# Gated cross attention and a mixture of experts on eight cores: weighted sums of two duos in a row, a table of bank pairs, and one fill per weight buffer

## Chip, cores and metric

One Trainium2 chip. All eight cores run the same program, each on 4 of the 32 batches. The metric is the device time of the slowest core, in microseconds, as the median of several runs.

## What is computed

```python
x = x + tanh(g_xattn) * xattn(layernorm(x), ctx)          # x, ctx: 32 x 64 x 256
x = x + tanh(g_ffn) * ffn(layernorm(x))

# xattn: 8 heads of 64, for each batch
q = Wq @ x;  k, v = split(Wkv @ ctx)                      # channels 64, positions 256
out = softmax(q^T k) @ v^T                                # 256 x 256 scores per head
return Wout @ out + bout

# ffn: 2048 tokens of 256, 8 routed experts (top 2 by softmax score) and a shared one
h_e = (silu(x @ w1_e.T) * (x @ w3_e.T)) @ w2_e.T          # inner size 128
return sum over the two best e of score_e * h_e + h_shared
```

## The kernel before

Each core holds 4 batches as two token pairs of 128 tokens. All products that matter are made with a high and a low part: an operand is copied to the rounded type float32r (high, on ScalarE), the rest (low) is subtracted from it on VectorE or GpSimd, and three matmuls (high high, low high, high low) replace one.

**Folded weights.** Wk and Wq of a head are multiplied once (`key_projections`, from `wqk_s`, in two parts), Wv and Wout as well (`value_projections`, from `wvo_s`). So keys are projected context, and scores are the normalised x against those keys.

**The units of attention.** A half (index m or n, 8 of them, `HALVES`) is four heads of one batch, a duo (d, 16 of them, `DUOS`) two heads. TensorE fills pairs of PSUM banks (two banks of 2 KB), and each use has a letter:
- G(m), `keys`: 6 matmuls, keys of a half. ScalarE copies `kh` (`keys_high`), VectorE subtracts `kl` (`keys_low`).
- S(s), `hi_scores`: 2 matmuls, rough scores for half the rows of a half. VectorE reduces them to row maxima (`maxima`, 128x1024 elements). Two S make one half.
- M(m), `max_rows`: 4 small matmuls that turn the maxima. ScalarE copies them to `mx` (`max_in`).
- P(d), `duo_scores`: 12 matmuls of exact scores, then 2 that subtract the maxima with `sel`. ScalarE takes the exponential into `ex` (`expo`).
- V(b), `values`: 6 matmuls. ScalarE copies them to `u` (`values_out`).
- W(d), `weighted`: 32 small matmuls (128 rows by 64 columns of the array, where the other products take 64 rows by 128) of `ex` with `u`, whose last column of ones gives the denominators. They go to the two banks `pa_banks`, in groups of three heads, or single heads in the last batch. VectorE divides (`denominators`, `divide`, `divide_and_add`, called by `normalized`), GpSimd adds heads (`add_first_heads`, `add_last_heads`).
- Y(0), X(0), R(0): for the first token pair, turned sums, turned tokens and the router's logits (`route`).

**Order.** Every engine's order is written out by hand in a loop over turns n from -2 to 8. On TensorE (L582 to L600): P(2n), S(2n+3), G(n+2), W(2n-1), P(2n+1), then Y, X or R in turns 5, 6, 7, V in odd turns, S(2n+4), W(2n), M(n+1). `RING` lists the uses in that order, and use number k takes bank pair k modulo 3; `ring` waits till the reader of the use three before has finished. Ahead of some first uses `keep_busy` issues dummy matmuls of zeros, counted in `BUSY`: 15 at the start, 3 ahead of G0, 4 ahead of S0, 4 ahead of V0, 2 ahead of M0, and 4 later ahead of the last token turn.

**Weights of the experts.** Nine matrices of 384 KB (`w_raw`), in three buffers. SP (L347 to L362) issues the first three behind the context's loads, then the residual `xr`, and each later one when GpSimd has split the one three before (`wl_done`). ScalarE copies the high part in turns 0 to 6 (`weights_high`), GpSimd subtracts the low part (`weights_low`, L1061).

**Loads.** SP issues `wqk` in two parts, ScalarE's queue `xc_s` of batch 0 (x and context in one) and `kst` (`small`: identity, selectors, gates, router weights). When `xc_s` of batch 0 is in, SP issues `wvo`, `xc_s` of batch 1 and of batches 2 and 3.

**After the last turn.** TensorE computes h(e), the hidden products of experts 0 to 3 for the first token pair (`hidden_by_tokens(e, 0)`), turns the last sums (`turn_sums`, L518), and waits for the normalised tokens of the second pair. Their path: VectorE's `residual(1)` (x1, statistics, `mvt` at L881), GpSimd's `token_rstd(1)` (`vet` L1087, `rstdt` L1089), VectorE's `token_norm` (L887), TensorE's turn (L525). On GpSimd `token_rstd(1)` stands behind `weights_low(7)` and `weights_low(8)`. After it come routing and the nine experts.

## Time and profile before

| | us |
|---|---|
| median of 3 runs | 90.95 (89.89 to 91.43) |
| the profiled execution | 91.6 |
| its span, slowest core | 89.6 (cores 86.4 to 89.6) |
| TensorE busy | 81.7, 91% of the span |
| VectorE, ScalarE, GpSimd busy | 63.2, 49.4, 45.5 |

The profile follows one execution. The span runs from the first to the last instruction of the slowest core (core 6), and some 2 us of the execution's time lie outside it. Rows of a timeline begin with start and duration in us, then the engine, the line, and output<-inputs; in brackets stands how long the engine was idle before it and who released it.

### The profile page before, as it was taken

How to read it: one execution, taken by the hardware profiler on the slowest of the kernel's cores; microseconds unless marked ns; L12 is line 12 of the kernel's file. 1: busy time of each engine (PE TensorE's matmuls, PEld its weight loads, DVE VectorE, ACT ScalarE, POOL GpSimd, SP SyncE). 2: the span in 40 equal slices, each digit the busy share in tenths (PEclk: the TensorE clock that was granted, in tenths of full speed). 3: DMA queues.
4: the chain of work that ended last, by engine and by line, in shares of the span. 5: the costliest groups of instructions: out<-in, count | busy, mean ns of one | idle time of the engine just before them, and what ended most of it. 6: DMA issues, size and time to landing. Idle time of an engine off the chain costs nothing.

```text
span 89.6 us, 2797 instructions; the slowest of 8 cores (86.4 to 89.6 us)
## 1 busy us (share of the span) xinstructions
PE 81.7 (91%) x1138; PEld 67.3 (75%) x1138; DVE 63.2 (71%) x153; ACT 49.4 (55%) x88; POOL 45.5 (51%) x62
## 2 busy tenths in 40 slices
PE   6837999979999999999999999999899999999940
PEld 3325483759878888799887888889769899999930
DVE  2004479699869976699858994757635998676990
ACT  2303436793977768779677676647023635638520
POOL 3006920630966989059890379905930003475760
PEclk9999999999999999999999999999999999999996
DMA  0763999800006032500244000600000000000003
GB/s 0 145 131 26 166 166 414 349 3 0 7 0 176 7 75 104 158 25 0 39 144 160 27 0 4 183 0 0 7 0 0 0 0 0 0 0 7 0 0 117
DMA packets 2748, 5.92 MB, mean 66 GB/s; under 512 B 304, under 2 KB 944, under 8 KB 2736
## 3 DMA queue, kind: packets, MB, share of 16 engines
q1 hardware_dynamic: 2448, 5.38, 21.0%
q10 hardware_dynamic: 288, 0.37, 2.3%
q8 instruction: 9, 0.15, 0.7%
q14 instruction: 3, 0.02, 0.1%
HBM read 5.48 MB, written 0.26 MB: 64 GB/s over the span
## 4 chain that ended last, share of the span: by engine, by line
PE 73%; DVE 8%; DMA 7%; issue 4%; ACT 3%; POOL 2%; SPq 0%; ACTq 0%; DVEq 0%
PE pa_banks L509 18%; PE ring_banks L478 13%; DMA wqk_s<-in_wqk 7%; PE ring_banks L451 5%; PE ring_banks L485 4%; PE ring_banks L435 4%; PE ring_banks L423 3%; PE ring_banks L373 2%; PE ring_banks L569 2%; PE ring_banks L546 2%; PE ring_banks L572 2%; PE ring_banks L570 2%; DVE x L968 2%; DVE acc L853 2%; PE ring_banks L547 2%
## 5 line engine op out<-in xcount | busy, mean ns | idle before, releaser
L825 DVE TENSOR_REDUCE nmax<-ring_banks 128x4 fp32r<-128x1024 f32 x16 | 19.5, 1218 | 4.7 <-PE ring_banks L451 4.7
L678 ACT ACTIVATE ex<-ring_banks 128x1024 f32<-128x1024 f32 x16 | 16.4, 1026 | 9.6 <-PE ring_banks L485 9.5
L1061 POOL TENSOR_TENSOR w_lo<-w_raw,w_hi 128x768 fp32r<-128x768 f32 x9 | 16.5, 1839 | 3.2 <-ACT w_hi L690 3.2
L509 PEld LDWEIGHTS pa_banks<-u,ex 128*64 128x64 f32 x480 | 15.2, 138 | 3.4 <-issue 2.7
L509 PE MATMUL pa_banks<-u,ex 128*64 128x65 f32 x480 | 17.3, 225 | 0.0
L1131 POOL TENSOR_TENSOR x<-x,ys 128x256 f32<-128x256 f32 x8 | 5.9, 740 | 9.9 <-ACT ys L756 9.5
L1051 POOL TENSOR_TENSOR cl<-xc_s,ch 128x256 fp32r<-128x256 f32 x4 | 2.9, 737 | 15.4 <-ACT ch L643 15.4
L478 PE MATMUL ring_banks<-xh,kh 64*128 64x256 f32 x64 | 7.9, 326 | 0.3 <-ACT ex L678 0.3
L451 PE MATMUL ring_banks<-kh,xh 64*128 64x512 f32 x32 | 7.5, 465 | 0.4 <-DVE nmax L825 0.3
L690 ACT ACTIVATE w_hi<-w_raw 128x768 fp32r<-128x768 f32 x9 | 7.5, 844 | 0.0
L373 PE MATMUL ring_banks<-zeros 128*1 128x256 f32 x28 | 6.2, 382 | 1.0 <-POOL zeros L1035 0.9
L478 PE MATMUL ring_banks<-xh,kl 64*128 64x256 f32 x64 | 6.4, 279 | 0.0
L478 PE MATMUL ring_banks<-xl,kh 64*128 64x256 f32 x64 | 6.4, 277 | 0.0
L742 ACT ACTIVATE th<-ring_banks 128x256 f32<-128x256 f32 x9 | 3.4, 383 | 5.3 <-PE ring_banks L572 3.6
L485 PE MATMUL ring_banks<-mx,sel 64*128 64x512 f32 x32 | 6.3, 391 | 0.0
L816 DVE TENSOR_TENSOR kl<-ring_banks,kh 128x512 fp32r<-128x512 f32 x8 | 5.5, 684 | 1.0 <-ACT kh L660 0.8
L660 ACT ACTIVATE kh<-ring_banks 128x512 fp32r<-128x512 f32 x8 | 4.7, 593 | 1.8 <-PE ring_banks L423 1.8
L478 PEld LDWEIGHTS ring_banks<-xh,kh 64*128 64x128 f32 x64 | 4.8, 186 | 0.9 <-ACT ex L678 0.5
L569 PE MATMUL ring_banks<-xth,w_hi 128*128 128x256 f32 x20 | 5.4, 294 | 0.0
L947 DVE SCALAR_TENSOR_TENSOR hs<-th,ring_banks 128x256 f32<-128x256 f32 x9 | 3.7, 411 | 2.2 <-ACT th L742 2.2
L788 DVE BATCH_NORM_STATS2 bn<-xc_s 128x6 f32<-128x256 f32 x4 | 1.6, 418 | 5.2 <-DMA xc_s<-in_xc 5.2
L570 PE MATMUL ring_banks<-xth,w_lo 128*128 128x256 f32 x20 | 5.2, 282 | 0.0
(135 smaller groups left out, 198.6 us busy)
## 6 DMA issues: line engine op xcount, KB each, us to landing
w_raw<-in_w_all SPq DMA_DIRECT2D x9, 384.0 KB, 3.4
xc_s<-in_xc SPq DMA_DIRECT2D x1, 512.0 KB, 7.5
xc_s<-in_xc ACTq DMA_DIRECT2D x1, 256.0 KB, 5.9
...
wvo_s<-in_wvo SPq DMA_DIRECT2D x1, 256.0 KB, 4.2
xc_s<-in_xc SPq DMA_DIRECT2D x1, 256.0 KB, 6.7
xr<-in_xres SPq DMA_DIRECT2D x1, 256.0 KB, 8.5
...
```

Of the source, the lines that this page charges most:

```text
L373: pe.matmul(banks[0:1, 0, 0:N], zeros[:, :], zeros[:, :].broadcast_to([P, N]), start=True, stop=True)
L451: mm = pe.matmul(banks[:, g, :], xh[b][rows, P * ib:P * ib + P], kh[m % 3][rows, :, :].rearrange("r p j -> r (p j)"), start=True, stop=True)
L478: pe.matmul(banks[:, g, N * jb:N * jb + N], w[m % 3][rows, p, P * jb:P * jb + P], moving[b][rows, :], start=(step == 0 and jb == 0), stop= ...
L485: mm = pe.matmul(banks[:, g, :].rearrange("j (b i) -> j b i", i=N), sel[rows, p, :], mx[m % 2][rows, :].unsqueeze(1).broadcast_to([C, JB, ...
L509: mm = pe.matmul(units[q:q + C, JB * heads.index(h) + ib, :], ex[d % 4][:, g, jb, P * ib + q:P * ib + q + C], u[b % 2][:, jb, h, :], start ...
L569: pe.matmul(bank_, w1_of(w_hi[e], m, db), xth[:, db, :], start=(db == 0), stop=False)
L570: pe.matmul(bank_, w1_of(w_lo[e], m, db), xth[:, db, :], start=False, stop=False)
L678: act.activation(ex[d % 4][:, :, :, :].rearrange("j g b i -> j g (b i)"), ring_of("P", d), ACT.Exp).then_inc(exp_done, 1)
L690: act.activation(w_hi[e][:, :], w_raw[e % len(w_raw)][:, :], ACT.Copy).then_inc(wh_done, 1)
L825: dve.tensor_reduce(columns, ring_of("S", s).rearrange("i g (p j) -> i g p j", j=N), AX.X, ALU.max, negate=True).then_inc(max_done, 1)
L1061: pool.tensor_tensor(w_lo[e][:, :], w_raw[e % len(w_raw)][:, :], w_hi[e][:, :].bitcast(F32), ALU.subtract).then_inc(wl_done, 1)
L1131: pool.tensor_tensor(x1[:, 1, :], x1[:, 1, :], ys[e % 2][:, :], ALU.add).then_inc(y2_done[1], 1)
```

## The change

- **Turns.** The loop covers turns 1 to 7 only. What came before is written out singly in an order of its own (opening): the value projections go behind G1, the products of P(0) and P(2) are issued ahead of M(0) and M(1) (`duo_products`), V(0) and S(2) go behind P(0). In turns 2 to 6 TensorE's order becomes P(2n), G, S, W(2n-1), W(2n), M, V, Y, S, P(2n+1). In turn 7 X(0) stands ahead of P(15), and W(14) and W(15) follow the turns. R(0) goes; `route(0)` is computed behind h(3), and one copy takes both logits. Y and X move one turn later.
- **Bank pairs.** `uses_in` gives each use its pair (scores, maxima, keys change with the turn), `HEAD` gives the opening's. `EARLIER` finds the previous use of the same pair, for which `ring` waits. The last batch has head groups of two, two and four single heads, and the wait for a free sums bank asks for the group two before.
- **Weights.** Nine buffers. SP waits for the context of batches 2 and 3, then issues each fill when the one before has landed. `SPLIT_IN` gives the turn in which each is split.
- **Loads.** x and context of batch 0 are separate transfers, `kst` moves to SP, behind the context of batch 0.
- **Dummies.** 18 at the start, none ahead of V0 and M0.
- **Other engines.** Their orders follow. `cl` and `xn` of batch 0 are made by VectorE, `cl(0)` behind `ml(0)`; `xn` of batch 1 by GpSimd. `context_high(1)` on ScalarE stands ahead of `expo(0)`. `turned_high(0)` and `turned_low(0)` become one instruction each, `turned(0)` stands behind the last exponential, ahead of `weights_high(7)`.

```diff
-BUSY = {"start": 15, "products": 3, "keys": 4, "weights": 4, "values": 2, "tokens": 4}
+BUSY = {"start": 18, "products": 3, "keys": 4, "weights": 0, "values": 0, "tokens": 4}
 G_BUFS = LAG + 1
+SPLIT_IN = {1: [0], 2: [1], 3: [2], 4: [3], 5: [4, 5], 6: [6], 7: []}
+AT_ONCE = 1
...
+LAST_GROUPS = [(0, 1), (2, 3), (4,), (5,), (6,), (7,)]
 NG = len(GROUPS)
+LAST_BANKS = NG * LAST + len(LAST_GROUPS) - 2
+RING_PAIRS = 3
...
+    scores, maxima, keys = -n % RING_PAIRS, (1 - n) % RING_PAIRS, (2 - n) % RING_PAIRS
+    other = [("V", (n + 1) // 2, keys)] if n % 2 else [("Y", 0, keys)] if n == HALVES - 2 else []
+    if n == 1:
+        uses = [("S", 2 * n + 3, maxima), ("G", n + 2, keys), ("P", 2 * n + 1, scores), *other, ("S", 2 * n + 4, maxima), ("M", n + 1, scores)]
+    elif n == HALVES - 1:
+        uses = [("P", 2 * n, scores), ("X", 0, maxima), ("P", 2 * n + 1, scores)]
+    else:
+        uses = [("P", 2 * n, scores), ("G", n + 2, keys), ("S", 2 * n + 3, maxima), ("M", n + 1, maxima if n == HALVES - 2 else scores if other else keys)]
+        uses += [*other, ("S", 2 * n + 4, maxima), ("P", 2 * n + 1, scores)]
+    many = {"P": DUOS, "S": 2 * HALVES, "G": HALVES, "V": B, "M": HALVES, "Y": 1, "X": 1}
+    return [((use, i), pair) for use, i, pair in uses if i < many[use] and (use, i) not in HEAD]
...
+HEAD = {("G", 0): 0, ("S", 0): 1, ("S", 1): 2, ("G", 1): 0, ("M", 0): 2, ("P", 0): 1, ("V", 0): 2, ("S", 2): 0, ("P", 1): 1,
+        ("S", 3): 2, ("G", 2): 0, ("M", 1): 1, ("S", 4): 1, ("P", 2): 2}
+PAIRS_USED = [*HEAD.items()] + [use for n in TURNS for use in uses_in(n)]
+RING, PAIR_OF = [[used[k] for used in PAIRS_USED] for k in range(2)]
 RING_AT = {use: n for n, use in enumerate(RING)}
-RING_PAIRS = 3
+EARLIER = [max((m for m in range(n) if PAIR_OF[m] == PAIR_OF[n]), default=None) for n in range(len(RING))]
...
+        w_raw = [sb(f"w_raw{e}", [P, W_COLS]) for e in range(EXPERTS)]
...
-            return ring_banks[:, RING_AT[use, i] % RING_PAIRS, :, :]
+            return ring_banks[:, PAIR_OF[RING_AT[use, i]], :, :]
...
-            def load_weights(e):
-                need(sp, wl_done, e - len(w_raw) + 1)
-                sp.dma_start(w_raw[e % len(w_raw)][:, :], w_all[e, :, :]).then_inc(w_in[e % len(w_raw)], 16)
             for i in range(2):
                 sp.dma_start(wqk_s[:, 2 * i:2 * i + 2, :], wqk[:, 2 * i:2 * i + 2, :]).then_inc(wqk_in[i], 16)
-            sp.wait_ge(xc0_in, 16)
+            sp.wait_ge(c0_in, 16)
+            sp.dma_start(kst[:, :], small).then_inc(small_in, 16)
             sp.dma_start(wvo_s[:, :, :], wvo).then_inc(wvo_in, 16)
             sp.dma_start(xc_s[:, 1, :, :], xc[:, 1, :, :]).then_inc(xc1_in, 16)
             sp.dma_start(xc_s[:, 2:B, :, :], xc[:, 2:B, :, :]).then_inc(xc_in, 16)
-            for e in range(len(w_raw)):
-                load_weights(e)
-            sp.dma_start(xr[:, :, :], xres).then_inc(xr_in, 16)
-            for e in range(len(w_raw), EXPERTS):
-                load_weights(e)
+            sp.wait_ge(xc_in, 16)
+            for e in range(EXPERTS):
+                if e == 2:
+                    sp.dma_start(xr[:, :, :], xres).then_inc(xr_in, 16)
+                if e >= AT_ONCE:
+                    sp.wait_ge(w_in[e - AT_ONCE], 16)
+                sp.dma_start(w_raw[e][:, :], w_all[e, :, :]).then_inc(w_in[e], 16)
...
-                if turn >= RING_PAIRS:
-                    last, j = RING[turn - RING_PAIRS]
+                if EARLIER[turn] is not None:
+                    last, j = RING[EARLIER[turn]]
...
-                if d == DUOS - 1:
-                    pe.wait_ge(lg_done, 1)
...
-                    if h == heads[0] and m < NG * LAST + HEADS - 2:
-                        need(pe, norm_done, m - 1)
+                    if h == heads[0] and 2 <= m < LAST_BANKS:
+                        pe.wait_ge(norm_done, normed(m - 2))
...
+            ring("G", 0)
+            ring("S", 0)
+            ring("S", 1)
+            ring("G", 1)
+            value_projections()
+            pe.wait_ge(max_done, 1)
+            duo_products(ring_of("P", 0), 0)
+            ring("M", 0)
+            ring("P", 0)
+            ring("V", 0)
+            ring("S", 2)
+            ring("P", 1)
+            ring("S", 3)
+            ring("G", 2)
+            weighted(0)
+            ring("M", 1)
+            pe.wait_ge(max_done, 4)
+            duo_products(ring_of("P", 2), 2)
+            ring("S", 4)
+            ring("P", 2)
             for n in TURNS:
-                ring("P", 2 * n)
-                ring("S", 2 * (n + 1) + 1)
+                if n > 1:
+                    ring("P", 2 * n)
+                if n == 1:
+                    ring("S", 2 * n + 3)
+                    weighted(1)
+                    ring("G", n + 2)
+                    ring("P", 2 * n + 1)
+                    ring("V", 1)
+                    ring("S", 2 * n + 4)
+                    weighted(2)
+                    ring("M", n + 1)
+                    continue
                 ring("G", n + 2)
+                ring("S", 2 * n + 3)
                 weighted(2 * n - 1)
-                ring("P", 2 * n + 1)
-                if n == HALVES - 3:
-                    ring("Y", 0)
-                if n == HALVES - 2:
-                    ring("X", 0)
-                if n == HALVES - 1:
-                    ring("R", 0)
+                if n < HALVES - 1:
+                    weighted(2 * n)
+                ring("M", n + 1)
                 if n % 2:
                     ring("V", (n + 1) // 2)
-                ring("S", 2 * (n + 2))
-                if n == -2:
-                    value_projections()
-                weighted(2 * n)
-                ring("M", n + 1)
+                if n == HALVES - 2:
+                    ring("Y", 0)
+                if n == HALVES - 1:
+                    ring("X", 0)
+                ring("S", 2 * n + 4)
+                ring("P", 2 * n + 1)
+            weighted(DUOS - 2)
+            weighted(DUOS - 1)
             hidden_by_tokens(0, 0)
             turn_sums(None, PAIRS - 1).then_inc(ring_filled, 1)
             for e in range(1, EARLY):
                 hidden_by_tokens(e, 0)
+            route(0)
             keep_busy(BUSY["tokens"], pa_banks)
...
-            act.dma_start(xc_s[:, 0, :, :], xc[:, 0, :, :]).then_inc(xc0_in, 16)
-            act.dma_start(kst[:, :], small).then_inc(small_in, 16)
+            act.dma_start(xc_s[:, 0, 0, :], xc[:, 0, 0, :]).then_inc(x0_in, 16)
+            act.dma_start(xc_s[:, 0, 1, :], xc[:, 0, 1, :]).then_inc(c0_in, 16)
             key_weights_high(0)
             context_high(0)
             key_weights_high(1)
+            keys_high(0)
+            act.wait_ge(small_in, 16)
+            act.activation(sel[:, :, :], kst[:, K_SEL:K_SEL + 2].unsqueeze(2).broadcast_to([P, 2, P]), ACT.Copy).then_inc(sel_done, 1)
+            keys_high(1)
+            value_weights_high()
+            max_in(0)
+            context_high(1)
+            expo(0)
+            values_out(0)
+            expo(1)
+            keys_high(2)
+            max_in(1)
+            act.activation(tg[:, :], kst[:, K_GATE:K_GATE + 2], ACT.Tanh).then_inc(tanh_done, 1)
             for n in TURNS:
                 expo(2 * n)
                 keys_high(n + 2)
-                if n == -2:
-                    act.wait_ge(small_in, 16)
-                    act.activation(sel[:, :, :], kst[:, K_SEL:K_SEL + 2].unsqueeze(2).broadcast_to([P, 2, P]), ACT.Copy).then_inc(sel_done, 1)
-                    value_weights_high()
-                if 0 <= n < HALVES - 1:
-                    weights_high(n)
-                expo(2 * n + 1)
+                if n % 2 and (n + 3) // 2 < B:
+                    context_high((n + 3) // 2)
+                if n == 1:
+                    expo(2 * n + 1)
+                    values_out(1)
+                    max_in(n + 1)
+                    weights_high(0)
+                    continue
+                for e in SPLIT_IN[n]:
+                    weights_high(e)
+                max_in(n + 1)
                 if n % 2:
                     values_out((n + 1) // 2)
-                    if (n + 3) // 2 < B:
-                        context_high((n + 3) // 2)
-                if n == HALVES - 2:
+                if n == HALVES - 1:
                     turned_high(0)
-                max_in(n + 1)
-                if n == HALVES - 2:
-                    turned(0)
-                if n == 0:
-                    act.activation(tg[:, :], kst[:, K_GATE:K_GATE + 2], ACT.Tanh).then_inc(tanh_done, 1)
+                expo(2 * n + 1)
+            turned(0)
...
+            dve.wait_ge(ch_done, 1)
+            dve.tensor_tensor(cl[0][:, :], xc_s[:, 0, 1, :], ch[0][:, :].bitcast(F32), ALU.subtract).then_inc(cl_done, 1)
             key_weights_low(1)
             norm_high(0)
+            norm_full(0)
+            keys_low(0)
+            maxima(0)
+            maxima(1)
+            value_weights_low()
+            keys_low(1)
+            stats(1)
+            aggregate(1)
+            maxima(2)
+            norm_high(1)
+            maxima(3)
+            keys_low(2)
+            maxima(4)
...
+                maxima(2 * n + 3)
                 keys_low(n + 2)
-                normalized(2 * n - 1)
-                if n == -1:
-                    stats(1)
-                    aggregate(1)
-                if n == HALVES - 3:
-                    residual(0)
-                if n == HALVES - 2:
-                    turned_low(0)
-                if n == HALVES - 1:
-                    logits_out(0)
-                maxima(2 * (n + 2))
-                normalized(2 * n)
-                if n % 2 and (n + 3) // 2 < B:
-                    norm_high((n + 3) // 2)
-                    norm_full((n + 3) // 2)
-                if n == 0:
+                if n == 1:
+                    normalized(1)
+                    maxima(2 * n + 4)
+                    normalized(2)
                     for b in range(2, B):
                         stats(b)
                     for b in range(2, B):
                         aggregate(b)
+                    continue
+                if n == 2:
+                    norm_high(2)
+                    norm_full(2)
+                if n == HALVES - 1:
+                    token_norm(0)
+                normalized(2 * n - 1)
+                if n == HALVES - 2:
+                    residual(0)
+                if n < HALVES - 1:
+                    normalized(2 * n)
+                if n == HALVES - 1:
+                    turned_low(0)
+                maxima(2 * n + 4)
+                if n == 3:
+                    norm_high(B - 1)
+                    norm_full(B - 1)
+                if n == 4:
                     dve.wait_ge(tanh_done, 1)
                     dve.tensor_tensor(tgb[:, :], tg[:, 0:1], kst[:, K_BO:K_BO + 1], ALU.mult).then_inc(tg_done, 1)
                     dve.tensor_scalar(hgf[:, :], tg[:, 1:2], 0.5, None, ALU.mult).then_inc(tg_done, 1)
                     dve.wait_ge(tg_done, 2)
                     dve.tensor_copy(comb[:, :, 0], hgf[:, :].broadcast_to([P, PAIRS])).then_inc(tg_done, 1)
+            normalized(DUOS - 2)
+            normalized(DUOS - 1)
...
+                if n == 5:
+                    residual_x()
+                if n % 2 and (n + 3) // 2 < B:
+                    context_low((n + 3) // 2)
+                if n % 2 == 0 and n // 2 + 1 < B:
+                    x_low(n // 2 + 1)
+                if n == 1:
                     rstd_of(slice(2, B), 3)
-                    residual_x()
-                if n > 0 and n % 2 and (n + 3) // 2 < B:
-                    context_low((n + 3) // 2)
-                if n == HALVES - 3:
+                if n == HALVES - 2:
+                    add_last_heads(n // 2 - 1)
                     token_rstd(0)
-                if n > 0 and n % 2 and n < 2 * LAST:
+                for e in SPLIT_IN[n]:
+                    weights_low(e)
+                if n % 2 and n < HALVES - 1:
                     add_first_heads(n // 2)
-                if n > 0 and n % 2 == 0 and n <= 2 * LAST:
+                if n % 2 == 0 and n < HALVES - 2:
                     add_last_heads(n // 2 - 1)
-                    if n // 2 + 1 < B:
-                        x_low(n // 2 + 1)
-                if 0 <= n < EXPERTS:
-                    weights_low(n)
+            weights_low(LATE)
+            weights_low(EXPERTS - 1)
```

## Rows read from the trace of the kernel before

**Rows 1.** The head of the page: span and number of instructions.

```profile
span 89.6 us, 2797 instructions; the slowest of 8 cores (86.4 to 89.6 us)
```

**Rows 2.** View of the cores: span and mean granted TensorE clock of core 3.

```profile
core 3: 86.4 us, clock 0.999
```

**Rows 3.** Core 6 by stage: length, busy PE, PEld, DVE, ACT, POOL, clock, DMA.

```profile
22.50:61.00 38.50, 38.50 (x732) 32.48 (x730) 30.07 (x60) 27.84 (x40) 25.98 (x28) 1.00 0.21 64
```

**Rows 4.** Timeline of core 6, the opening, to the third exponential.

```profile
1.15 0.46 ACTq L708 DMA_DIRECT2D kst<-in_small  x1
...
6.00 0.69 PE L381 MATMUL ring_banks<-wqk_s 64*64 64x64 f32 x8 [1.77 <-DMA wqk_s<-in_wqk]
...
6.68 0.43 DVE L788 BATCH_NORM_STATS2 bn<-xc_s 128x6 f32<-128x256 f32 x1 [5.22 <-DMA xc_s<-in_xc]
...
11.13 1.13 PE L391 MATMUL pa_banks<-wvo_s 64*64 64x64 f32 x32
...
12.77 0.28 PE L423 MATMUL ring_banks<-ch,mh 64*128 64x256 f32 x2
...
17.13 1.03 ACT L678 ACTIVATE ex<-ring_banks 128x1024 f32<-128x1024 f32 x1 [0.65 <-PE ring_banks L485]
...
22.56 1.02 ACT L678 ACTIVATE ex<-ring_banks 128x1024 f32<-128x1024 f32 x1 [0.56 <-PE ring_banks L485]
```

**Rows 5.** Timeline of core 3: first product with weights, first exponential.

```profile
4.66 0.45 PE L381 MATMUL ring_banks<-wqk_s 64*64 64x64 f32 x8 [0.42 <-DMA wqk_s<-in_wqk]
...
13.98 1.02 ACT L678 ACTIVATE ex<-ring_banks 128x1024 f32<-128x1024 f32 x1 [0.65 <-PE ring_banks L485]
```

**Rows 6.** DMA issues of core 6: number, KB each, median us from issue to landing.

```profile
w_raw<-in_w_all SPq DMA_DIRECT2D x9, 384.0 KB, 3.4
...
wvo_s<-in_wvo SPq DMA_DIRECT2D x1, 256.0 KB, 4.2
xc_s<-in_xc SPq DMA_DIRECT2D x1, 256.0 KB, 6.7
...
kst<-in_small ACTq DMA_DIRECT2D x1, 106.5 KB, 6.2
```

**Rows 7.** Timeline of TensorE on core 6: G, W and P in turn 3.

```profile
34.19 0.28 PE L423 MATMUL ring_banks<-ch,ml 64*128 64x256 f32 x2
34.31 0.28 PE L423 MATMUL ring_banks<-cl,mh 64*128 64x256 f32 x2
34.51 1.15 PE L509 MATMUL pa_banks<-u,ex 128*64 128x65 f32 x32
35.60 0.50 PE L478 MATMUL ring_banks<-xh,kh 64*128 64x256 f32 x4
35.94 0.40 PE L478 MATMUL ring_banks<-xh,kl 64*128 64x256 f32 x4
36.17 0.40 PE L478 MATMUL ring_banks<-xl,kh 64*128 64x256 f32 x4
```

**Rows 8.** Groups of instructions on core 6: busy, mean ns, idle before.

```profile
L825 DVE TENSOR_REDUCE nmax<-ring_banks 128x4 fp32r<-128x1024 f32 x16 | 19.5, 1218 | 4.7 <-PE ring_banks L451 4.7
...
L705 ACT ACTIVATE xt<-ring_banks 128x256 f32<-128x256 f32 x1 | 0.4, 371 | 0.0
```

**Rows 9.** Timeline of core 6, end of the attention part.

```profile
59.57 0.61 PE L535 MATMUL ring_banks<-kst,xt 128*128 128x8 f32 x4
60.11 1.15 PE L509 MATMUL pa_banks<-u,ex 128*64 128x65 f32 x32
61.09 1.10 PE L509 MATMUL ring_banks<-u,ex 128*64 128x65 f32 x32
...
61.51 3.63 POOL L1061 TENSOR_TENSOR w_lo<-w_raw,w_hi 128x768 fp32r<-128x768 f32 x2 [3.18 <-ACT w_hi L690]
...
64.86 0.18 DVE L881 BATCH_NORM_AGGREGATE mvt<-bn6t 128x2 f32<-128x6 f32 x1
...
65.12 0.19 POOL L1087 TENSOR_TENSOR vet<-mvt,eps 128x1 f32<-128x1 f32 x1
```

135 lines of the change are left out of this document (65 added, 70 removed).

## The prediction

> **What bounds it now.** I read the page, the cores, the busy time by stage, the opening on two cores, the steady turns, and the end of the attention part. The profiled execution took 91.6 us around a span of 89.6 [rows 1], so 2.0 us lie outside the span, which I keep. From 22.5 to 61 us TensorE is busy for all of 38.5 us while VectorE has 30.1, ScalarE 27.8 and GpSimd 26.0 [rows 3]: there only less TensorE time helps, and each other engine has 8 us of slack. In the opening the bound is a chain: weights land, keys, maxima, first exponential. Cores differ only there: core 3 starts its first exponential at 13.98 and ends at 86.4, core 6, the slowest, at 17.13 and 89.6 [rows 1, 2, 4, 5]; the rest is 72.4 and 72.5 us. So whatever the slowest core gains before its first exponential it keeps, and later gains count on all cores. All sums below are for core 6.
>
> **Opening, before the first exponential.** Before, TensorE runs S0, the value projections (start 11.13, 1.13 long), S1, G1 (first of three steps at 12.77, the last done at about 13.2), then V0 and S2, and only then M0 and P0 [rows 4]. The change puts P0's products and M0 straight behind the value projections, and V0 and S2 behind P0.
> - Arrivals. 618.5 KB (wqk, xc of batch 0, `small`) landed by 1.15 + 6.2 = 7.35 us [rows 4, 6]; I take the start of the flow as 2.7, which makes about 133 KB per us. `small` (106.5 KB) leaves this load: at most 0.8 us earlier, at least 0; I take 0.5. The two halves of xc matter only through ch and cl. cl and the full copy of batch 0 move to VectorE, which waits there for data anyway (BN_STATS, its first work on data, is at 6.68 [rows 4]) and so hides them.
> - G1 then ends at 13.2 - 1.1 (value projections gone from before it) - 0.5 = 11.6.
> - wvo, issued when xc is in, landed at 6.68 + 4.2 = 10.9 [rows 4, 6]. It is now issued behind `small` on SP: 0.4 for the extra issue, 0.8 for its bytes, less 0.2: 11.9. This is the next thing late. xc of batch 1 (issued 0.4 behind wvo, 6.7 us to landing, so about 13.8) is moved by the same 0.8, but the weight fills of all cores no longer compete, since SP now waits for xc first; I call that even. It is used by ScalarE only after M0's copy.
> - Value projections 11.9 to 12.5 if TensorE is at 2.4 GHz, to 13.0 if at 1.2. P0's products take three steps, 0.34 + 0.23 + 0.23 = 0.8 [rows 7]: 13.5. M0 0.15: 13.65; its maxima are ready, as S0 ends where the value projections began, at 11.13 - 0.5 = 10.7 with its latency, and two reductions of 1.22 [rows 8] give 13.1. Copy 0.4 with its latencies 0.5, last term 0.4: first exponential at 14.6. Because two cold steps and a late xc can each add some tenths, I take 14.8. Gain 2.3, bounds 1.4 and 3.1.
> - From there to exponential 2 it took 22.56 - 17.13 = 5.43 [rows 4]. Now VectorE is the chain: maxima 2 starts when S2 is done at about 15.8, then xh of batch 1 (0.4) and maxima 3: 15.9 + 1.2 + 0.4 + 1.2 = 18.7; M1, its copy, S4 and the last term of P2 make 1.6: 20.3, which is 5.5. Loss 0.1. Opening in all: 2.2.
>
> **Bank pairs by turn.** The fixed rotation of three pairs becomes a table. I followed each pair through the turns. In turn 1, V1 takes the pair of G3 and waits for kl of half 3, which VectorE computes behind maxima 5. Carried on by the same sums, maxima 5 ends at 22.8, kh at 22.9, kl at 23.65, and TensorE is there at 23.4. A wait of 0.3, once. In the later turns the closest call is W(2n), which needs the exponential of P(2n), just made: exponentials of 1.03 one behind the other end 2.25 us after P(2n) starts, and TensorE gets there at P 1.03, G 0.35, S 0.24, W 1.1 = 2.7. Slack 0.45, so nothing. Banks for the group sums: what W needs freed was divided a turn earlier. Loss 0.3, bounds 0 and 2.4 (0.4 in each of six turns).
>
> **Two duos behind one another.** A weighted sum alone between other matmuls costs a changeover on both sides: the step before it is 0.20 instead of 0.12; it is 1.09 long to the next product's start, where one followed by another is 61.09 - 60.11 = 0.98; the first step after it is 0.34 instead of 0.23 [rows 7, 9]. That is 0.08 + 0.11 + 0.11 = 0.30. Turns 2 to 6 lose one such pair of changeovers each: 5 x 0.30 = 1.5 gained. Bounds 0.5 (if the changeover only moves to the other side of the pair) and 1.5. I take 1.45.
>
> **Weights.** Nine buffers, filled in a chain from about 15 us on. One fill takes 3.4 us [rows 6], so nine take 31 and the last is in at 46, xr with them; weight 6 is split after 50 and the last two after 60. Hidden; without that cover each late fill would cost up to 3.4. The Trainium skill (DMA: Bandwidth & Descriptors, Rules for kernel authors) says the opposite of this change, to move 1 MiB or more at once. By its Anatomy of one DMA a fill of 384 KB alone would be 2.0 + 0.9 = 2.9 us, an estimate, so nine are 26 us and still early: the trace's 3.4 us and the page give the same end.
>
> **End of attention.** R0 (0.54, 59.57 to 60.11) goes from before W14 to where TensorE waits for tokens, and X0 moves from turn 6 to 7 at no cost. But GpSimd decides here. It splits weights 7 and 8 from 61.51 to 65.14 and only then starts vet at 65.12; the statistics were ready at 65.04, so it was already level [rows 9]. Count from P15's end, 59.57. VectorE's statistics come at 4.8 instead of 5.47, R0 being gone. Yet ScalarE now does turned(0) (0.37, [rows 8]) before it hands over weight 7, so GpSimd is free only at 5.57 + 0.38 = 5.95. The gain of R0 goes into that wait, and 0.38 is lost. Bounds: gain 0.3 (were the splits not in the way), loss 0.8. h(1) to h(3), the new route(0) and four dummies end at about 6.7, before tokens at 7.1: hidden. The one logits copy in place of two is off the path, and the expert stage is unchanged.
>
> **Three more start dummies** fill TensorE's idle time before the weights land at 6.0: nothing, unless they keep the clock (below).
>
> **Sum.** -2.2 + 0.3 - 1.45 + 0.38 = -3.0 us. Against the profiled 91.6: 88.6. Since the median of the runs shown, 90.95, is 0.64 below that execution, the forecast for the median is 88.0, 3.3% faster. Its own range is 87.2 to 88.8.
>
> **Rivals.**
> 1. *TensorE runs warm in the opening.* On core 3 the first matmuls after the dummies take 0.45 us for eight, on core 6 0.69 [rows 4, 5]; core 6 idled 1.8 us before them, core 3 0.4, and the first step of G1, at 12.77 with 0.28, is on core 6 the first at its later length. With more dummies and earlier weights the slowest core may look like core 3: another 0.9 in the opening, time 87.1. Against: the granted clock shows no difference between them. Chance 0.17.
> 2. *Data decide the opening.* The first exponential waits for c0, wvo or xc of batch 1, as these are behind `small` or share the engines with other rows. Then the opening gains 0.8 and the time is 89.4. The Trainium skill (DMA: Bandwidth & Descriptors, Queues, rings and completion order) has the rings of two issuers take turns packet by packet. As a mechanism of this kernel: with 1 KB rows the ACT queue no longer gets twice wqk's share, c0 lands with wqk's second half, towards the end of that load, at about 7.1 instead of 6.68, and the gain shrinks by 0.4: time 88.4, inside my range. Chance 0.2.
> 3. *Waits in the turns.* kl or a copy comes late behind weight splits (two in turn 5): 0.4 in six turns, 2.4 less the 0.3 counted, time 90.1. Within 2%. Chance 0.17.
> 4. *Slower.* W(2n) waits for the exponential of P(2n) in each turn 2 to 7. This eats the slack of 0.45 first; only above 1.25 us lateness of ScalarE per turn do six waits of 0.8 pass the gain of 3.0 and the 1.8 that make 2%. At 0.9 each: 5.4, time 93.4. For it: ScalarE has context, weights and values copies in the same turn. Against: 27.8 of 38.5 us busy, and these stand behind the exponential. Chance 0.06.
>
> **Numbers.** My forecast has 0.4, the rivals 0.17, 0.2, 0.17, 0.06. A measurement of this kernel can tell 2% from no change, so the border is 89.1. Faster by over 2%: 0.4 + 0.17 + part of rival 2 (0.08) = 0.65. Within 2%: 0.28. Slower: 0.07. The range for 8 in 10 goes from 86.7 (opening at its best) to 90.2 (rival 3).
>
> **What would show it.** First exponential on the slowest core at about 14.8, exponential 2 at 20.3. In turns 2 to 6, W pairs of about 2.1 us with no TensorE wait, and an even turn 0.3 shorter. A GpSimd row vet that starts where the split of weight 8 ends, with the statistics about 1.1 earlier. Last weight landed by 50. I am wrong if the first exponential waits for a DMA, if TensorE has waits above 0.1 us between 22 and 58, or if the rest after exponential 2 is not about 0.8 shorter.

## The result, and the profile after the change

The changed kernel took 90.56 us (median of 12 runs, 89.32 to 97.79), the kernel before, run beside it, 91.01 us (12 runs, 89.89 to 93.15). The ratio is 0.989, with a 95% interval of 0.985 to 0.994: 1.1% faster, where 3.3% and 88.0 us were forecast. The measured time lies above the forecast range, which ended at 90.2. The profiled execution took 90.06 us, 2.06 of it outside the span, against 91.6 and 2.0 before. A ratio here compares only the fast executions of each kernel (roughly those within 1.5% of its fastest), a median takes them all.

The head of the changed kernel's page, answering to [rows 1]:

```profile
span 88.0 us, 2787 instructions; the slowest of 8 cores (86.5 to 88.0 us)
```

Core 2 is now the slowest. The first rows of its opening, out of its timeline (start, length, engine and line, operation, operands, idle before), answer to [rows 4]:

```profile
3.87 0.43 DVE L856 BATCH_NORM_STATS2 bn<-xc_s 128x6 f32<-128x256 f32 x1 [2.41 <-DMA xc_s<-in_xc]
...
6.36 0.43 SPq L372 DMA_DIRECT2D wvo_s<-in_wvo  x1
...
10.36 0.69 PE L410 MATMUL pa_banks<-wvo_s 64*64 64x64 f32 x32 [1.01 <-DMA wvo_s<-in_wvo]
10.99 0.50 PE L497 MATMUL ring_banks<-xh,kh 64*128 64x256 f32 x4
...
13.11 1.03 ACT L734 ACTIVATE ex<-ring_banks 128x1024 f32<-128x1024 f32 x1 [0.33 <-PE ring_banks L510]
```

The first exponential starts at 13.11, 4.0 earlier than the 17.13 of the slowest core before, and P0's products stand straight behind the value projections as intended. The slowest core in four pieces, before and after; the last three are the same on all cores within 0.25 us:

| piece, us | before | after | difference | forecast |
|---|---|---|---|---|
| start to exponential 0 | 17.13 | 13.11 | -4.02 | -2.3 |
| exponential 0 to 2 | 5.43 | 5.53 | +0.10 | +0.1 |
| exponential 2 to 15 | 37.12 | 39.21 | +2.09 | -1.15 |
| exponential 15 to the end | 29.92 | 30.15 | +0.23 | +0.38 |
| span | 89.6 | 88.0 | -1.6 | -3.0 |

So the opening gave more than I asked of it, and the turns, where I had put 1.15 of gain, lost 2.1. But the two profiled executions lie on opposite sides of their medians, 0.64 above before and 0.50 below after. The last three pieces hardly differ between cores, so these 1.1 us lie in the opening: between medians it gained some 2.9 and not 4.0 (an estimate: the 0.45 between the medians, and the 2.4 lost later). All TensorE rows of core 2 between 20 and 60 us that have an idle time before them:

```profile
21.89 0.50 PE L454 MATMUL ring_banks<-nh,ch 64*128 64x512 f32 x2 [0.47 <-DVE kl L884]
...
29.08 0.50 PE L470 MATMUL ring_banks<-kh,xh 64*128 64x512 f32 x2 [0.81 <-DVE xh L864]
...
31.68 0.39 PE L442 MATMUL ring_banks<-ch,mh 64*128 64x256 f32 x2 [0.22 <-DVE nmax L893]
...
54.33 1.15 PE L532 MATMUL pa_banks<-u,ex 128*64 128x65 f32 x32 [0.17 <-ACT ex L734]
56.18 0.49 PE L548 MATMUL ring_banks<-kst,tn 128*128 128x128 f32 x2 [0.70 <-DVE tn L956]
```

Before the change there was none on the same core. The first is V1's wait for kl, forecast as 0.3; the other four I had said would not come. Four of the five name VectorE. What VectorE and GpSimd did at the second and at the last of them:

```profile
26.96 1.82 POOL L1150 TENSOR_TENSOR w_lo<-w_raw,w_hi 128x768 fp32r<-128x768 f32 x1
27.80 1.14 DVE L864 TENSOR_SCALAR xh<-xc_s,mv,rstd 128x256 fp32r<-128x256 f32 x1
28.74 1.05 POOL L1156 TENSOR_TENSOR o<-o 128x384 f32<-128x384 f32 x1
28.86 1.10 DVE L867 TENSOR_SCALAR xn<-xc_s,mv,rstd 128x256 f32<-128x256 f32 x1
...
54.13 1.82 POOL L1150 TENSOR_TENSOR w_lo<-w_raw,w_hi 128x768 fp32r<-128x768 f32 x1
54.27 2.02 DVE L956 TENSOR_SCALAR tn<-x,mvt,rstdt 128x128 f32<-128x128 f32 x2
```

The copy xh of batch 2 took 1.14 us. It ended at 28.94, 0.16 after the GpSimd split beside it (28.78); xn ended at 29.96, 0.17 after the add beside it (29.79). In the opening the same copy took 0.41. The row of a blocked instruction is long, not late: VectorE looks busy all this time, and the page shows no idle time on it.

The end of the attention part, answering to [rows 9]:

```profile
58.77 0.38 ACT L761 ACTIVATE xt<-ring_banks 128x256 f32<-128x256 f32 x1
...
59.96 3.63 POOL L1150 TENSOR_TENSOR w_lo<-w_raw,w_hi 128x768 fp32r<-128x768 f32 x2 [4.01 <-ACT w_hi L746]
...
62.51 0.18 DVE L950 BATCH_NORM_AGGREGATE mvt<-bn6t 128x2 f32<-128x6 f32 x1
...
63.54 0.20 POOL L1176 TENSOR_TENSOR vet<-mvt,eps 128x1 f32<-128x1 f32 x1
```

As forecast: the statistics are ready at 62.69, and vet starts 0.85 later, where the split of weight 8 ends.

### The profile page after: what moved, and what is told of

Its sections match the earlier page's. It is cut to its first block, busy times and chain, and to the rows that moved or that the text cites. A ratio compares the mean times of both kernels' runs of the same rounds, so it can differ in the third digit from the quotient of the medians.

```text
span 88.0 us, 2787 instructions; the slowest of 8 cores (86.5 to 88.0 us)
## 1 busy us (share of the span) xinstructions
PE 78.4 (89%) x1135; PEld 66.3 (75%) x1135; DVE 65.2 (74%) x150; ACT 49.4 (56%) x87; POOL 44.7 (51%) x61
## 4 chain that ended last, share of the span: by engine, by line
PE 52%; DVE 18%; DMA 10%; ACT 7%; POOL 5%; issue 4%; ACTq 1%; SPq 0%; DVEq 0%
PE pa_banks L532 13%; PE ring_banks L497 10%; DMA xc_s<-in_xc 5%; DMA wvo_s<-in_wvo 4%; POOL w_lo L1150 4%; PE ring_banks L470 4%; PE ring_banks L510 3%; PE ring_banks L442 3%; PE ring_banks L454 3%; DVE nmax L893 3%; PE ring_banks L594 2%; ACT ex L734 2%; DVE tn L956 2%; PE ring_banks L597 2%; PE ring_banks L595 2%
## 5 line engine op out<-in xcount | busy, mean ns | idle before, releaser
L532 PEld LDWEIGHTS pa_banks<-u,ex 128*64 128x64 f32 x480 | 14.8, 138 | 2.8 <-issue 2.2
L532 PE MATMUL pa_banks<-u,ex 128*64 128x65 f32 x480 | 16.2, 224 | 0.2 <-ACT ex L734 0.2
L470 PE MATMUL ring_banks<-kh,xh 64*128 64x512 f32 x32 | 6.7, 421 | 1.0 <-DVE xh L864 0.8
L497 PE MATMUL ring_banks<-xh,kh 64*128 64x256 f32 x64 | 7.3, 302 | 0.2 <-ACT ex L734 0.2
L497 PEld LDWEIGHTS ring_banks<-xh,kh 64*128 64x128 f32 x64 | 5.5, 185 | 1.8 <-ACT ex L734 0.6
L1140 POOL TENSOR_TENSOR cl<-xc_s,ch 128x256 fp32r<-128x256 f32 x3 | 2.2, 739 | 7.8 <-ACT ch L699 7.8
L392 PE MATMUL ring_banks<-zeros 128*1 128x256 f32 x25 | 5.1, 376 | 0.9 <-POOL zeros L1124 0.9
L725 ACT ACTIVATE mx<-ring_banks 66x256 fp32r<-66x256 f32 x8 | 3.0, 380 | 4.2 <-PE ring_banks L484 4.2
```

Source lines behind the costliest of these rows:

```text
L470: mm = pe.matmul(banks[:, g, :], xh[b][rows, P * ib:P * ib + P], kh[m % 3][rows, :, :].rearrange("r p j -> r (p j)"), start=True, stop=True)
L497: pe.matmul(banks[:, g, N * jb:N * jb + N], w[m % 3][rows, p, P * jb:P * jb + P], moving[b][rows, :], start=(step == 0 and jb == 0), stop= ...
L532: mm = pe.matmul(units[q:q + COLS, JB * heads.index(h) + ib, :], ex[d % 4][:, g, jb, P * ib + q:P * ib + q + COLS], u[b % 2][:, jb, h, :], ...
```

## The experiments

Theory A: VectorE's copies from SBUF to SBUF wait for a GpSimd instruction beside them, and the new order of TensorE has no cover for that; with V1's wait this is the loss of the turns. Theory B: the new order waits by itself, and a wait taken away comes back as another one.

The runs were made in three groups, each beside the kernel before, and the changed kernel was not run again in them. So I compare with it by pieces. These repeat: from exponential 2 to 15 it had 39.20 to 39.24 on all cores, and s3, s4, d1 and o2, whose edits do not touch the turns, have 39.20 to 39.26.

**Splits moved away in turn 2.** GpSimd splits weight 0 and adds the first heads of batch 0 after x_low(2), and splits weights 1 and 2 in turn 3.

```diff
+                if n == 2:
+                    weights_low(0)
+                    add_first_heads(0)
-                for e in SPLIT_IN[n]:
+                for e in {1: [], 2: [], 3: [1, 2]}.get(n, SPLIT_IN[n]):
                     weights_low(e)
-                if n % 2 and n < HALVES - 1:
+                if n % 2 and 1 < n < HALVES - 1:
```

> The changed kernel with one edit on GpSimd: in turns 1 and 2 the split of weight 0 and the first head addition wait until the normalised copies of batch 2 are made (they stand behind x_low(2)), and weight 1 is split in turn 3. In the trace of the changed kernel VectorE's xh of batch 2 takes 1.14 us beside GpSimd's split of weight 0, where the same row takes 0.41 elsewhere, and S8 on TensorE waits 0.8 us for it; G5 then waits 0.4. Theory A (the turns lose by VectorE being slowed and late beside GpSimd): xh of batch 2 takes about 0.4, the two waits shrink from 1.3 to below 0.4, and exponential 2 to exponential 15 goes from 39.2 to 38.2, time 0.9 to 1.0 us less. Theory B (the table of bank pairs itself makes the waits, whatever GpSimd does): xh gets shorter but G5 and S8 still wait, and the time stays.

Measured: 91.38 us, ratio 0.995 (0.991 to 0.999); from exponential 2 to 15 39.11, only 0.1 less. VectorE and GpSimd on core 2, and TensorE's next wait:

```profile
26.70 0.41 DVE L864 TENSOR_SCALAR xh<-xc_s,mv,rstd 128x256 fp32r<-128x256 f32 x1
...
33.62 3.68 POOL L1150 TENSOR_TENSOR w_lo<-w_raw,w_hi 128x768 fp32r<-128x768 f32 x2
...
34.77 0.84 DVE L864 TENSOR_SCALAR xh<-xc_s,mv,rstd 128x256 fp32r<-128x256 f32 x1
35.53 1.92 DVE L867 TENSOR_SCALAR xn<-xc_s,mv,rstd 128x256 f32<-128x256 f32 x1
...
39.24 0.31 PE L484 MATMUL ring_banks<-ident_r,nmax 64*66 64x64 f32 x4 [0.96 <-DVE kl L884]
```

In turn 2 the copy is back at 0.41 and TensorE's waits of 0.81 and 0.22 are gone: turns 2 and 3 are 1.13 shorter. But I had pushed two splits beside the copies of batch 3. The first split ends at about 35.46 (half of 3.68), xh at 35.61; the second at 37.30, xn at 37.45. Each copy ended 0.15 after the split that it met: 0.84 and 1.92 are no fixed slowdown, but the rest of the other engine's instruction. The delay reached TensorE as 0.96 before M4 and made turn 4 1.03 longer. The missing gain speaks for B only at first sight: the cause was moved, not removed.

**The split of weight 6 ahead of the first half's statistics.**

```diff
                 if n == HALVES - 2:
+                    weights_low(6)
                     add_last_heads(n // 2 - 1)
                     token_rstd(0)
+                    continue
```

> The changed kernel with one edit on GpSimd in turn 6: weight 6 is split ahead of the last head addition and the token statistics, not behind them, so that GpSimd is idle while VectorE makes tn of the first token pair. Before the edit tn takes 2.0 us for two instructions beside the split and X on TensorE waits 0.7 for it. Theory A (shared slowing): tn takes 0.6, X does not wait, time 0.7 less. Theory B (tn is slow for another reason, or the wait is the statistics'): tn stays near 2 us, no gain.

Measured: 92.44 us, ratio 0.996 (0.988 to 1.003), but from exponential 2 to 15 38.40, 0.81 less, as A says. The view of the tile tn (min, median and max of one in ns), first of the changed kernel, then of this one:

```profile
L956 DVE TENSOR_SCALAR tn<-x,mvt,rstdt x4: 335/344/1758, 54.3 to 64.7; 128x128 f32<-128x128 f32 x4
```

```profile
L956 DVE TENSOR_SCALAR tn<-x,mvt,rstdt x4: 341/344/346, 54.6 to 63.7; 128x128 f32<-128x128 f32 x4
```

One instruction of 0.34 had become 1.76. The fastest core of this run had 85.7 us and the slowest, late in its opening, 90.7, so the time does not show the 0.8; the piece does.

**turned(0) behind weights 7 and 8** on ScalarE.

```diff
-            turned(0)
             for e in range(HALVES - 1, EXPERTS):
                 weights_high(e)
+            turned(0)
```

> The changed kernel with turned(0) on ScalarE moved behind the high parts of weights 7 and 8. The prediction said that it delays GpSimd by 0.38 and that GpSimd's free time sets the statistics of the second token pair. If so, vet starts 0.3 to 0.4 earlier behind the last exponential and the time falls by 0.3 to 0.4; h(2) may take 0.1 of it back. If the tail is set by VectorE, nothing changes.

Measured: 91.11 us, ratio 0.991 (0.987 to 0.995); from exponential 15 to the end 29.86, 0.31 less. So this handover was the tail's loss, and the tail was GpSimd's. The ratio, no better than the changed kernel's 0.989, does not show it; the piece does.

**15 start dummies instead of 18.**

```diff
-BUSY = {"start": 18, "products": 3, "keys": 4, "weights": 0, "values": 0, "tokens": 4}
+BUSY = {"start": 15, "products": 3, "keys": 4, "weights": 0, "values": 0, "tokens": 4}
```

> The changed kernel with 15 start dummies in place of 18. Theory A (the three dummies keep TensorE's rate up in the opening, which is a good part of the opening's gain of 3.4 to 4.0 us against a forecast of 2.3): the first products with weights take 0.69 for eight instead of 0.45, several cores run the opening at the long lengths, the first exponential of the slowest core comes 0.5 to 1.5 later, time 0.4 to 1.0 more. Theory B (the gain is the order and the loads): no difference beyond 0.2.

Measured: 92.16 us, ratio 1.001 (0.995 to 1.006). The first weight product comes at 3.9 to 4.2 instead of 4.3 to 4.8, but exponential 0 still stands 2.7 to 3.3 behind the start of the value projections, and on the slow cores wvo sets that start. All later pieces are unchanged. The ratio is worse than the changed kernel's by about what theory A asks for, but so it is in s1 and s2 of the same group, which have 18 dummies. The first exponential comes at 12.88 in the mean of the cores and at 14.83 on the slowest; s1 to s3 have 12.69 to 12.96 and 14.4 to 15.4. So theory B holds.

**No low parts at all**, after the change (n1) and before (n2). The expert products read the high part instead, so both leave out a part of the result. The edit of n1; n2 has the same:

```diff
...
-                pool.tensor_tensor(w_lo[e][:, :], w_raw[e][:, :], w_hi[e][:, :].bitcast(F32), ALU.subtract).then_inc(wl_done, 1)
+                pool.tensor_tensor(w_lo[e][:, 0:1], w_raw[e][:, 0:1], w_hi[e][:, 0:1].bitcast(F32), ALU.subtract).then_inc(wl_done, 1)
```

> The changed kernel, but GpSimd's low part of each expert weight is one column instead of 768, and the expert products read the high part in its place, so the output is not the reference's. Theory A (VectorE's work from SBUF to SBUF is slowed by a GpSimd split that runs beside it, which cost the turns): the high and full copies of batches 2 and 3 take 0.41 us each again, the two normalizing instructions of the first token half 0.60 together in place of 2.02, and from exponential 2 to 15 it takes 39.2 - 1.2 (turns 2 and 3) - 0.8 (turn 6) = 37.2. Theory B (the new order itself waits): the durations come back or not, but the stretch stays above 38.7. The late weights' splits are gone too, so the rest after exponential 15 gets 0.9 shorter, 29.3.

> The kernel before with the same one-column splits and high parts read in their place (not the reference's output). Theory A (only the new order lets GpSimd's splits fall beside VectorE's copies): the kernel before loses nothing to them, so from exponential 2 to 15 it still takes 37.1 +- 0.2. Rival (both kernels pay the same for it): it falls by 1 us or more here too, and then the neighbourhood of the two engines does not explain the difference between the kernels.

Measured: 88.38 us for n1 and 92.49 for n2, one run each. From exponential 2 to 15 n1 has 37.32 (39.21 with the splits) and n2 37.11 (37.12 with them). So 1.9 us of the turns hung on GpSimd's splits, in the changed kernel alone. Behind exponential 15 n1 has 29.6, 0.55 less; 0.9 was expected. The kernel before does not avoid the neighbourhood: on its core 2 xn took 1.10 beside an add, and ended 0.15 after it.

```profile
28.14 1.06 POOL L1067 TENSOR_TENSOR o<-o 128x384 f32<-128x384 f32 x1
28.25 1.10 DVE L799 TENSOR_SCALAR xn<-xc_s,mv,rstd 128x256 f32<-128x256 f32 x1
```

There TensorE did not wait for it. The waits that n1 leaves TensorE in the turns:

```profile
21.34 0.51 PE L454 MATMUL ring_banks<-nh,ch 64*128 64x512 f32 x2 [0.48 <-DVE kl L884]
...
52.71 1.15 PE L532 MATMUL pa_banks<-u,ex 128*64 128x65 f32 x32 [0.17 <-ACT ex L734]
```

**The second weighted sum of turns 2 to 6 apart again.**

```diff
-                if n < HALVES - 1:
-                    weighted(2 * n)
                 ring("M", n + 1)
...
                 ring("S", 2 * n + 4)
+                if n < HALVES - 1:
+                    weighted(2 * n)
```

> The changed kernel with the second weighted sum of turns 2 to 6 taken away from the first and put just ahead of the odd product, as before the change (five pairs apart). My forecast priced the changeovers at 0.30 us a turn: from exponential 2 to 15 it then takes 39.2 + 1.5 = 40.7. Rival, by the first look at the even turns (5.38 to 5.13): 0.25 a turn, 40.45. Second rival: where TensorE waits for VectorE anyway, an earlier maximum gives it back, and it stays within 0.5 of 39.2.

Measured: 96.22 us in one run; from exponential 2 to 15 43.3 on three cores and 44.7 on five. None of my three sizes. The five were granted half the clock for some 3 us in turns 2 and 3 (core 1: 0.50 from 30 to 32 us), the three were not, so 43.3 is the length without that. The rows of turn 4 on core 5 show why:

```profile
38.60 0.40 PE L510 MATMUL ring_banks<-mx,sel 64*128 64x512 f32 x2
...
39.71 1.15 PE L532 MATMUL pa_banks<-u,ex 128*64 128x65 f32 x32
41.70 0.31 PE L484 MATMUL ring_banks<-ident_r,nmax 64*66 64x64 f32 x4 [0.83 <-DVE kl L884]
```

With one weighted sum (1.09) between S and M instead of two, M has caught up with VectorE and waits 0.83 for kl, as in turn 2 (0.84); in the other turns it waits 0.33 for maxima. The second sum of a pair is cover, and so this run does not price the changeovers.

**Everything cleared (c1)**: splits of weights 0 to 2, and the additions of heads beside them, moved away from the copies of batches 2 and 3, split of weight 6 as above, V1 behind S6, turned(0) last.

```diff
...
-                    ring("V", 1)
                     ring("S", 2 * n + 4)
+                    ring("V", 1)
                     weighted(2)
...
```

> The changed kernel with the order on its side engines mended in four places: GpSimd does the splits of weights 0 to 2 only after VectorE has made the copies of batches 2 and 3, the split of weight 6 ahead of the first half's statistics, V of batch 1 stands behind S6 in turn 1, and ScalarE does its late copy of the first token half behind weights 7 and 8. Theory A: from exponential 2 to 15 39.2 - 1.2 (turns 2, 3) - 0.8 (turn 6) - 0.6 (V1's wait) = 36.6, the rest after it 29.9, so the profiled span is 2.9 shorter than the changed kernel's at the same first exponential, and the time 3.0 to 4.5% under the kernel before. Theory B (each wait that is taken away comes back as the next one, as in the run with the split of weight 0 moved): from exponential 2 to 15 stays above 38.0, and the time is 2% or less under the kernel before.

Measured: 90.81 us (88.06 to 91.18), before beside it 92.09; from exponential 2 to 15 37.37 to 37.47, between theory A's 36.6 and B's 38.0 and more, the rest 29.9. The fastest core came to 84.3 instead of 86.5, but the slowest to 89.1, and the medians differ by 1.4%, as B says (3.0 to 4.5% by A). No ratio with an interval stands behind this. The timeline of TensorE on that core 5, and its stages (length, busy PE, PEld, DVE, ACT, POOL, granted clock, DMA share and GB/s):

```profile
11.30 0.69 PE L410 MATMUL pa_banks<-wvo_s 64*64 64x64 f32 x32 [1.81 <-DMA wvo_s<-in_wvo]
...
14.13 0.66 PE L454 MATMUL ring_banks<-nh,ch 64*128 64x512 f32 x2
```

```profile
12.00:14.00 2.00, 1.48 (x18) 1.38 (x20) 1.30 (x3) 1.29 (x3) 0.15 (x1) 0.70 0.16 53
14.00:16.00 2.00, 2.00 (x12) 1.61 (x12) 0.50 (x2) 1.34 (x2) 1.79 (x4) 0.50 0.65 197
...
18.00:20.00 2.00, 2.00 (x36) 1.78 (x34) 1.71 (x2) 1.44 (x2) 0.53 (x1) 0.59 0.79 291
```

TensorE idled 1.81 us for wvo, and from about 13 to 19 us it was granted 0.50 of its clock, 1.2 GHz: a step of 0.40 takes 0.66, and exponentials 0 to 2 take 7.45 instead of 5.54. Two other profiles of this study had such a core, s1 and s2, with 1.37 and 1.54 us of idle time there (spans of 91.0 and 90.7). But s3 has a core that idled as long and kept a granted clock of 1.00 throughout its opening:

```profile
11.04 0.69 PE L410 MATMUL pa_banks<-wvo_s 64*64 64x64 f32 x32 [1.48 <-DMA wvo_s<-in_wvo]
```

**Cover for that wait (d1, the changed kernel; c2, everything cleared): eight more dummies.** c2 also lets the split of weight 6 wait for tn instead of going ahead of its statistics.

```diff
+            keep_busy(8, pa_banks)
             value_projections()
```

> The changed kernel with eight more matmuls on zeros ahead of the value projections, where its TensorE idles 1 to 1.8 us for wvo. On core 5 of the run with everything cleared, TensorE idled 1.81 us before the value projections and was then granted half its clock from about 13 to 19 us: 7.45 instead of 5.54 us from exponential 0 to 2. Theory C (the lower clock follows that idle time, and the cores that get it are often the slowest): with the cover hardly any core shows a mean clock under 0.975, and the time is 0.5 to 1.5 us shorter against the kernel before than the changed kernel's was, a ratio of 0.975 to 0.985; the stretches after exponential 2 stay at 39.2 and 30.2. Rival D (the half clock comes independently of it): such cores are as frequent as without the cover, and the ratio stays at 0.989.

> The run with everything cleared, with the same eight matmuls ahead of the value projections, and with GpSimd's split of weight 6 put behind the normalized first token half instead of ahead of its statistics (VectorE waited 0.88 us for rstd there, and TensorE 0.25 for the tokens). From exponential 2 to 15: 37.41 - 0.25 = 37.15. Theory C: few cores under 0.975 of the clock, the slowest core 1 to 2 us above the fastest instead of 2 to 4.5, and a time of 88.0 to 88.9 where the kernel before has 91.5 to 92: 3 to 4% faster. Rival D: the fastest core is at 84.3 as it was, but the slowest stays at 88 to 89 in most executions and the time is 90.5, 1.5% faster.

Measured: d1 90.20 us, ratio 0.999 (0.995 to 1.003); c2 88.99 us, ratio 0.985 (0.977 to 0.993); the kernel before 91.24. In d1 no core of 96 (12 executions) had a mean clock under 0.975, where the changed kernel had 10 of 104, the kernel before beside d1 12 of 136, c1 6 of 48, and c2 1 of 48. So with the cover the long stretches at half the clock are gone. The time part of theory C failed: d1's ratio is 0.999 where 0.975 to 0.985 was expected, and c2 is 1.5% faster by its ratio where 3 to 4% was expected (2.5% by the medians, 88.99 to 91.24). c2's cores end within 1.1 us of each other, as C said. c2's opening on core 4, its slowest, and the head of its page:

```profile
9.57 1.05 PE L392 MATMUL pa_banks<-zeros 128*1 128x256 f32 x8
10.64 0.69 PE L410 MATMUL pa_banks<-wvo_s 64*64 64x64 f32 x32
...
22.19 0.49 PE L454 MATMUL ring_banks<-nh,ch 64*128 64x512 f32 x2 [0.18 <-DVE kl L885]
```

```profile
span 85.8 us, 2804 instructions; the slowest of 8 cores (84.7 to 85.8 us)
```

From exponential 2 to 15 it has 37.02 (37.15 expected). c2 beats the kernel before, and by its median d1, on the same chip, by 1.2 us.

**The opening's old order with the new loads.**

```diff
-HEAD = {("G", 0): 0, ("S", 0): 1, ("S", 1): 2, ("G", 1): 0, ("M", 0): 2, ("P", 0): 1, ("V", 0): 2, ("S", 2): 0, ("P", 1): 1,
-        ("S", 3): 2, ("G", 2): 0, ("M", 1): 1, ("S", 4): 1, ("P", 2): 2}
+HEAD = {("G", 0): 0, ("S", 0): 1, ("S", 1): 2, ("G", 1): 0, ("V", 0): 1, ("S", 2): 2, ("M", 0): 0, ("P", 0): 1, ("P", 1): 0,
+        ("S", 3): 2, ("G", 2): 1, ("M", 1): 0, ("S", 4): 0, ("P", 2): 2}
...
-            pe.wait_ge(max_done, 1)
-            duo_products(ring_of("P", 0), 0)
-            ring("M", 0)
-            ring("P", 0)
             ring("V", 0)
             ring("S", 2)
+            ring("M", 0)
+            pe.wait_ge(u_done, 1)
+            duo_products(ring_of("P", 0), 0)
+            ring("P", 0)
...
+            values_out(0)
             max_in(0)
             context_high(1)
             expo(0)
-            values_out(0)
```

> The changed kernel with the opening's order of before: V of batch 0 and S2 ahead of M0 and P0, ScalarE's copy of the values ahead of the first maximum, and P0's products behind that copy; loads as changed. Theory A (the order is what brings the first exponential nearer to the value projections): from their start to exponential 0 it takes again 5.0 to 5.6 us, as on warm cores of the kernel before (5.55), instead of 2.75; their start itself stays where it is on each core, 9 to 11. Rival (only the loads and the warmer TensorE gained): 3 to 3.5.

Measured: 95.88 us; exponential 0 comes 6.6 to 7.2 behind the start of the value projections instead of 2.75 to 3.1. Core 0:

```profile
8.99 0.69 PE L410 MATMUL pa_banks<-wvo_s 64*64 64x64 f32 x32
11.35 0.50 PE L454 MATMUL ring_banks<-nh,ch 64*128 64x512 f32 x2 [1.66 <-DVE nmax L893]
...
13.44 0.80 PE L497 MATMUL ring_banks<-xh,kh 64*128 64x256 f32 x4 [0.59 <-ACT u L742]
```

More than the 5.55 of a warm core of n2: V0 waits 1.66 for VectorE, P0's products 0.59 for the copy of the values, and the steps behind them run at 0.63 instead of 0.40. The order, with its bank pairs, is what made the opening short. Seven of its eight cores have a mean clock under 0.975 (core 0: 0.50 from 14 to 18 us). So part of its length is the lower clock, and the order alone is worth less than these 4 us. Behind exponential 2 it loses 1.4 more, in turn 1, where TensorE waits 1.09 for maxima; I had not foreseen this.

**The first loads joined again**, the small constants behind them on ScalarE's queue.

> The changed kernel with the first loads of before: both halves of batch 0 in one transfer and the small constants behind it on ScalarE's queue, SP issuing wvo when the whole batch is in. Theory A (the split loads brought wvo earlier): wvo is issued at about 6.7 instead of 6.36, and the value projections start 0.4 to 1.0 later on average over the cores than the 9.2 of the changed kernel's profile. Rival (the small constants cost as much on the one queue as on the other): the same mean start within 0.3.

Measured: 91.42 us in one run. Value projections start at 9.96 in the mean of the cores, 9.44 in o1 beside it and 9.22 in the changed kernel's profile; but wvo was issued at 5.52 in the mean, not later than with split loads (5.71 and 5.62). With starts between 8.3 and 11.2 over the cores, one execution does not settle it.

## Why the forecast missed

**Opening: the chain was right, and the extra gain is in part luck.** From the start of the value projections to exponential 0 I had 2.9 (11.9 to 14.8), and it is 2.75 where wvo decides. In the mean of the cores this stretch went from 6.04 to 2.96. But 3.08 is not all order: half of the cores had value projections of 1.13 us before, and on those that had 0.69 it went from 5.56, a gain of 2.6. The start of the value projections on the slowest core is 0.8 later by my sum, and 0.77 earlier in the profile (11.13 to 10.36). This is at least in part the luck of one execution: in s1 to s4, with the same loads (in their group the kernel before, too, has 91.80 instead of 91.01), the slowest core starts them at 11.34 to 11.84, as my 11.9 has it, and has exponential 0 at 14.4 to 15.4 around my 14.8. wvo itself landed 0.4 later in the mean of the cores (8.52 to 8.91), and 0.8 to 1.1 later in s1 to s4. TensorE ran the value projections at 0.69 on all cores of this profile, so rival 1's warmer TensorE came as well: over the twelve profiles with changed openings 4 of 96 cores took longer, in the two before 8 of 16. I had read the 1.13 as a clock of 1.2 GHz, but core 6 of [rows 4] has a granted clock of 1.00 there. Rival 2's condition came too: on the slow cores TensorE waits for wvo and the first exponential follows it. Its price did not.

**Turns: the step that failed is "In the later turns the closest call is W(2n) [...] Slack 0.45, so nothing", with "Weights. [...] Hidden".** Both look at when GpSimd and VectorE have time, not at what they do to each other. I asked whether a buffer was filled early enough (it was: the last was issued before 41 us), and did not ask beside which VectorE instruction the split would fall. The second miss is the size of "Two duos behind one another": 1.45 forecast, about 0.5 measured. The Trainium skill (DMA: Bandwidth & Descriptors, Anatomy of one DMA) has the sum behind my estimate of 2.9 us for transfers that GpSimd issues; SP issues the fills, and they took 3.2 us in the median. The term by turns, from the start of the last term of each product on TensorE (core 2, of c2 core 4; n1 is without splits):

| stretch | before | after | n1 | c2 |
|---|---|---|---|---|
| P2 to P4 (turn 1) | 6.09 | 6.86 | 6.89 | 6.63 |
| P4 to P6 (turn 2) | 5.38 | 6.01 | 5.32 | 5.30 |
| P6 to P8 (turn 3) | 6.08 | 6.46 | 6.08 | 6.04 |
| P8 to P10 (turn 4) | 5.39 | 5.03 | 5.02 | 5.05 |
| P10 to P14 (turns 5, 6) | 11.95 | 11.22 | 11.22 | 11.21 |
| P14 to P15 (turn 7) | 2.22 | 3.65 | 2.84 | 2.83 |
| together | 37.11 | 39.23 | 37.37 | 37.06 |

Of the 3.3 between the forecast -1.15 and the measured +2.1:
- 1.86 is VectorE behind GpSimd's splits (after less n1): 0.69 in turn 2, 0.38 in turn 3, 0.81 in turn 7.
- 0.5 is turn 1. V1's wait for kl of half 3 was forecast as 0.3; the turn is 0.8 longer. V1 behind S6 took 0.25 off (6.61 in c1); the rest stays, and its cause is open.
- 0.9 is the pairs. The price of 0.30 holds where nothing waits: turn 4 is 0.36 shorter. But the other four pairs together gave 0.06 in turn 2, where S8 still waits for xh (in n1 it starts 0.15 behind xh's end), nothing in turn 3, and about 0.1 in turns 5 to 7, W13's wait of 0.17 taken off. In turn 3 P8 comes 1.16 behind P7 instead of the 0.95 of even turns: by the bank table it takes the pair of V2, whose copy ScalarE ends at 36.65, and P8 starts at 36.70. In w1, where a weighted sum more stands between V2 and P8, it is 0.94. No run tries this copy alone.

Rival 3, waits in the turns, was the right family at 0.17, and its 90.1 is near the 90.56. It named lateness behind splits, not an engine blocked by one, and its time is near because a larger loss in the turns met a larger gain in the opening. Rival 4 came once, at W13, for 0.17.

**Tail: right in its steps.** vet starts behind the split with the statistics 0.85 earlier (1.1 forecast); 0.23 lost (0.38 forecast); s3 gave it back with 0.31. **Start dummies:** s4 shows neither time nor clock changed by them. The change also sets "weights" and "values" to 0, and my forecast does not price that. No run does either: cores with a mean clock under 0.975 are as frequent in the kernel before (12 of 136) as in the changed one (10 of 104), and what d1 shows is that eight dummies put ahead of the value projections, where neither kernel has any, make them rare.

Of what I said would show me wrong, all three came: the first exponential hangs on a DMA, TensorE waits more than 0.1 us between 22 and 58, and the rest after exponential 2 is 2.3 longer, not 0.8 shorter.
